# First-layer experts by pages: ranked pairs, scattered rows and dynamic weights in a two-layer mixture-of-experts kernel

## The chip, the core and the metric

The kernel runs on one core of one Trainium2 chip. The metric is the time of one execution on the device in microseconds (us). The engines are called PE (matrix products), DVE (vector), ACT (activations), POOL (GpSimd, which also issues the indirect DMAs) and SP (which issues the plain DMAs). Each runs its own queue strictly in order and waits on semaphores.

## The reference, cut to what matters

Eight batches of 512 tokens with 128 features pass through two layers, all in float32. Each layer is an attention whose result multiplies the output of a mixture of experts. The part that the change touches is the mixture of the first layer: 8 experts with hidden width 352, two experts chosen per token.

```
logits = xt @ Wg.T;  scores = softmax(logits)            # 8 experts
w, idx = top_k(scores, 2);  w = w / (w.sum() + 1e-20)
cw = zeros(T, E).at[arange(T)[:, None], idx].add(w)
h = silu(einsum('td,ehd->teh', xt, W1)) * einsum('td,ehd->teh', xt, W3)
out = einsum('teh,edh->ted', h, W2);  y = einsum('te,ted->td', cw, out)
```

The reference computes every expert for every token; with the weights `cw`, only two of the eight count. The second layer has 160 experts of width 64, eight chosen per token, and a shared expert.

## The kernel before

**Two stages.** The first stage runs the first layer, batch by batch, and also sorts the tokens of the second layer: for each of the 8 x 512 x 8 pairs of token and expert it finds a place in a DRAM table `rows`, and POOL scatters the normed rows there (L1182, 32 indirect DMAs of 128 rows for each batch, in 8 parts of 4). The second stage walks that table by pages of 128 rows, runs the experts of the second layer, stores the results in `y_rows`, gathers 8 rows for each token and finishes.

**The block of a batch** (`f0`) is one list of 88 positions, written out by hand in the table `STEPS`. Every engine walks the same list and does its share at each position, so the table sets the order on each queue. In the block of batch b the experts of batch b run, with the attention of batch b (`ATTENTION`, positions 32 to 87), the residual and the second layer's routing of batch b-1 (the `res` steps, positions 0 to 64), and the norm and routing of batch b+1 (`norm0a` to `cw0_T`). Blocks 2 to 6 are a loop.

**The experts before** are dense: the 8 x 352 hidden columns are cut into 22 units of 128. Each unit takes three float32 products of 128x128 by 128x512: gate (L790), up (L796) and down (L806). The router's weights are multiplied in through a broadcast of `cw0T` over the partitions (L774) and eight products with `xn0T` on DVE (L1566); a second DVE operation per unit multiplies gate and up (L1580). All 22 down products add into one bank, `ACC`.

**Around it.** `res_silu` (L1014, ACT) takes the sum out of `ACC`, `res_gate` (L1380) multiplies it with the attention, then come transposes, the residual, a norm, the second router, the choice of eight, ranks and places, up to `place_f`, which writes `idx` (L1512). POOL's scatter waits for `idx`. Before that, at the start, SP issues loads for all weights and then zeroes the first 192 pages of `rows` (L461), loads half of `wgz` (L465) and all of `wd_1` (L467).

Of the kernel before, what the change touches and what calls it, by code (L numbers as in the profile page):

```python
# [5 lines left out]
F32 = mybir.dt.float32  # L6
# [14 lines left out]
U0 = E0 * HID0 // P  # L21
# [3 lines left out]
LAG = 2  # L25
TERMS = 4
RH = 3
ITEMS = U0 + E0
# [4 lines left out]
Q = 4  # L33
# [18 lines left out]
    xn0_ready=1, xn0T_ps=1, xn0T_ready=1, lg0_ps=1, e0_in=1, e0_ready=1, cw0_ready=1, cw0T_ps=1, cw0T_ready=1,  # L52
    rot_ready=1,
# [4 lines left out]
    gT0_ready=1, pT0_ready=1, p0_ps=1, x1_ready=1, xn1_ready=1, xn1T_ps=1, xn1T_ready=1, lg1_ps=1,  # L58
# [3 lines left out]
    g_ps=U0, ring_ps=ITEMS, ring_read=ITEMS, silu_ready=U0, down_done=U0 - 1, acc_done=1,  # L62

    rsq_in=3, rsq_ready=3,

    x_loaded=16, xr_loaded=16, x1_stored=16, xn1T_stored=16, scattered=16 * T * TOPK1,

    dve_link=0, pool_link=T * TOPK1 // PART,
)
LINKS = dict(dve_link=135)  # L70
# [42 lines left out]
def first_unit(e):  # L113

    return e * HID0 // P


def segments(u):

    e = u * P // HID0  # L120
    edge = min(P, (e + 1) * HID0 - u * P)
    n = next(n for n in (128, 64, 32) if edge % n == 0)
    return [(p, p + n, e + (p >= edge)) for p in range(0, P, n)]


BROADCAST = {0: [1]}
for e in range(2, E0):
    BROADCAST.setdefault(first_unit(e) - 2, []).append(e)
ITEM_UP, ITEM_CW = {}, {0: 0}
for u in range(U0):  # L130
    ITEM_UP[u] = len(ITEM_UP) + len(ITEM_CW)
    for e in BROADCAST.get(u, []):
        ITEM_CW[e] = len(ITEM_UP) + len(ITEM_CW)
# [3 lines left out]
for t in range(T):  # L137
    for at, name in ((32 + 2 * t, "qkv0"), (33 + 2 * t, "rope"), (45 + 10 * t, "qk_T"), (46 + 10 * t, "qkT_copy"),
# [3 lines left out]
STEPS = {0: ["res_silu"], 1: ["res_gate"], 3: ["res_T"], 4: ["res_add"], 6: ["res_norm"], 9: ["res_r1"],  # L142
         11: ["xn1_T", "xn1T_copy", "norm0a"], 12: ["router1"], 13: ["probs1"], 14: ["norm0b"], 15: ["topk1a"],
         17: ["xn0_T"], 18: ["xn0T_copy", "topk1b"], 20: ["router0", "exp0", "topk1c"], 21: ["rank"],
         22: ["place_a"], 25: ["place_b"], 27: ["place_c"], 31: ["place_d"], 35: ["place_e"], 39: ["place_f"], 40: ["scatter"],
         44: ["table"], 50: ["topk0a"], 62: ["topk0b"], 75: ["cw0_T", "cw0T_copy"]}
LAST_STEPS = {0: ["res_silu"], 1: ["res_gate"], 3: ["res_T"], 4: ["res_add"], 6: ["res_norm"], 9: ["res_r1"],
              11: ["xn1_T", "xn1T_copy"], 12: ["router1"], 13: ["probs1", "topk1a"], 14: ["topk1b"], 15: ["topk1c"], 16: ["rank"],
              17: ["place_a"], 18: ["place_b"], 21: ["place_c"], 22: ["place_d"], 25: ["place_e"], 26: ["place_f"], 27: ["scatter"],
              30: ["table"]}  # L150
for table in (STEPS, LAST_STEPS):
# [3 lines left out]
    for at, names in ATTENTION.items():  # L155
        table.setdefault(at, [])[:0] = names
RES = {"res_silu", "res_gate", "res_T", "res_add", "res_norm", "res_r1", "xn1_T", "xn1T_copy", "router1", "probs1",
       "topk1a", "topk1b", "topk1c", "rank", "place_a", "place_b", "place_c", "place_d", "place_e", "place_f", "table", "weights_a", "weights_b", "scatter"}

PRE = {"norm0a", "norm0b", "xn0_T", "xn0T_copy", "router0", "exp0", "topk0a", "topk0b", "cw0_T", "cw0T_copy"}  # L160
# [37 lines left out]
SEAM = {-1: ["res_T"], 2: ["xn1_T"], 3: ["xn1T_copy"], 5: ["router1"], 6: ["probs1"], 10: ["rank"], 26: ["table_row"]}  # L198
# [76 lines left out]
def kind(name, t):  # L275

    return "res" if name in RES else "pre" if name in PRE else "att"
# [15 lines left out]
def build(nc, a, out):  # L293
    ctx, first = ExitStack(), ExitStack()
    with ctx:
# [10 lines left out]
        wff = keep("wff", [P, GZ // 2 + 3 * U0 * P])  # L306
        wgz = wff[:, 0:GZ]
        w1_0, w3_0, w2_0 = (wff[:, GZ // 2 + i * U0 * P:GZ // 2 + (i + 1) * U0 * P] for i in range(3))
        w2_0 = w2_0.rearrange("p (u d) -> p u d", u=U0)
# [1543 lines left out]
```

## Time and profile before

| what | value |
|---|---|
| median of 3 runs | 1345.73 us (1339.68 to 1346.12) |
| the profiled execution's own time | 1349.73 us |
| its span, first to last instruction | 1347.9 us |
| busy: PE, DVE, ACT, POOL | 1146.4, 932.9, 616.2, 555.6 us |
| first stage, up to the last sum taken from ACC | 779.1 us |
| second stage, from there to the end | 568.8 us |

The span is what the trace shows; the execution's own time has 1.8 us around it, and it lies 4.0 us above the median. In the first stage the blocks follow each other at an even pace, and `gT` (L1014) marks the same place in each. In the second stage POOL gathers most of the time.

### The profile page before, as it was taken

What the parts mean: (1) busy time and instruction counts of PE and PEld (TensorE: products, weight loads), DVE (VectorE), ACT (ScalarE), POOL (GpSimd) and SP (SyncE); (2) the same over time, 40 slices, a digit from 0 to 9 for tenths busy, and PEclk for the clock granted to TensorE, in tenths of its full rate; (3) what the DMA queues carried; (4) which work ended last, traced back from release to release, by engine and by line L of the source; (5) the groups of instructions that cost most, each with busy time, mean ns of one, the idle gap of its engine ahead of it and who ended that gap; (6) DMA issues with size and microseconds to landing.
All of it is one profiled execution on the core that took longest, in us unless ns stands there. A gap on an engine that the chain in (4) does not pass through costs nothing. (4 is left out here: it accounts for less than half of the span.)

```text
span 1347.9 us, 22134 instructions
## 1 busy us (share of the span) xinstructions
PE 1146.4 (85%) x6696; PEld 646.8 (48%) x6696; DVE 932.9 (69%) x2795; ACT 616.2 (46%) x1296; POOL 555.6 (41%) x606
## 2 busy tenths in 40 slices
PE   5999999999999998999989989898697796977720
PEld 2434343444434344343333457596576576766510
DVE  4546867868868768768767626443956968769774
ACT  2424324224323333233222357788676676776610
POOL 0000360350550541632523502436656555666564
PEclk9999999999999999999999989899898998988955
DMA  9963013013012112121159278776475665756512
GB/s 298 295 254 93 23 40 96 24 41 94 32 47 78 36 44 86 37 76 42 37 165 290 84 217 269 241 247 202 131 247 152 202 193 177 228 156 191 183 42 59
DMA packets 155288, 183.59 MB, mean 136 GB/s; under 512 B 16092, under 2 KB 103708, under 8 KB 154548
## 3 DMA queue, kind: packets, MB, share of 16 engines
q1 hardware_dynamic: 138804, 148.82, 34.5%
q0 software_dynamic: 16384, 33.59, 8.9%
q8 instruction: 44, 0.72, 0.2%
q14 instruction: 56, 0.46, 0.1%
HBM read 83.79 MB, written 98.57 MB: 135 GB/s over the span
## 5 line engine op out<-in xcount | busy, mean ns | idle before, releaser
L1218 POOL DMA_INDIRECT y<-y_rows,idxy x256 | 262.5, 1025 | 180.6 <-DMA y<-y_rows,idxy 91.9
L1182 POOL DMA_INDIRECT rows<-xn,idx x256 | 254.0, 992 | 87.9 <-issue 84.6
L1045 ACT ACTIVATE hs<-GY 128x512 f32<-128x512 f32 x176 | 105.1, 597 | 289.4 <-PE GY L790 289.2
L806 PE MATMUL ACC<-hs,wff 128*128 128x512 f32 x352 | 189.1, 623 | 0.0
L790 PE MATMUL GY<-xn0T,wff 128*128 128x512 f32 x352 | 185.0, 607 | 0.0
L1754 DVE SCALAR_TENSOR_TENSOR V<-y,w8all,V 128x128 f32<-128x128 f32 x232 | 82.5, 356 | 113.9 <-PE V L943 98.6
L1162 POOL TENSOR_TENSOR ppause<-neg_half 128x1 f32<-128x1 f32 x64 | 14.2, 223 | 339.8 <-DVE idx L1512 232.3
L838 PE MATMUL U<-ident,xg 128*128 128x128 f32 x576 | 96.7, 293 | 55.1 <-ACT xT L1062 49.3
L796 PE MATMUL B<-xw,wff 128*128 128x512 f32 (+2 forms) x304 | 101.9, 609 | 8.0 <-DVE hs L1580 8.0
L838 PEld LDWEIGHTS U<-ident,xg 128*128 128x128 f32 x576 | 67.7, 148 | 80.6 <-issue 62.9
L1363 DVE TENSOR_TENSOR att<-X,causal 128x512 f32<-128x512 f32 x128 | 82.4, 686 | 33.8 <-PE X L687 19.6
L790 PEld LDWEIGHTS GY<-xn0T,wff 128*128 128x128 f32 x352 | 62.8, 191 | 73.2 <-issue 72.5
L1580 DVE TENSOR_TENSOR hs<-hs,B 128x512 f32<-128x512 f32 x96 | 65.6, 683 | 40.5 <-ACT hs L1045 24.2
L806 PEld LDWEIGHTS ACC<-hs,wff 128*128 128x128 f32 x352 | 57.4, 190 | 74.9 <-issue 45.4
L1062 ACT ACTIVATE xT<-U 128x512 f32<-128x512 f32 x144 | 86.2, 598 | 14.6 <-PE U L838 14.6
L1580 DVE TENSOR_TENSOR hs<-hs,U 128x512 f32<-128x512 f32 x80 | 54.9, 686 | 54.5 <-PE U L796 27.1
L1528 DVE SCALAR_TENSOR_TENSOR terms<-pp,p 128x160 f32<-128x160 f32 x256 | 83.4, 383 | 0.8
L796 PE MATMUL U<-xw,wff 128*32 128x512 f32 (+2 forms) x272 | 83.7, 604 | 0.0
L1155 POOL TENSOR_TENSOR rs<-rs,neg_half 128x4 f32<-128x4 f32 x16 | 16.4, 1025 | 161.8 <-DVE rs L1256 161.8
L861 PE MATMUL B<-wff,xT 128*128 x512 | 74.6, 292 | 6.3 <-ACT h L1071 6.0
L1071 ACT ACTIVATE h<-B 128x256 f32<-128x256 f32 (+1 forms) x144 | 69.7, 484 | 15.8 <-PE B L861 12.9
L861 PEld LDWEIGHTS B<-wff,xT 128*128 128x128 f32 x512 | 67.1, 204 | 10.2 <-issue 10.0
(283 smaller groups left out, 2060.8 us busy)
## 6 DMA issues: line engine op xcount, KB each, us to landing
xg<-rows SPq DMA_DIRECT2D x144, 256.0 KB, 3.8
y_rows<-ys SPq DMA_DIRECT2D x144, 256.0 KB
rows<-zero SPq DMA_DIRECT2D x2, 12288.0 KB, 47.0
rows<-zero SPq DMA_DIRECT2D x6, 2048.0 KB, 9.5
wd<-in_wd SPq DMA_DIRECT2D x1, 5120.0 KB, 24.6
wff<-in_w SPq DMA_DIRECT2D x3, 1408.0 KB, 8.9
rows<-xn,idx POOLq DMA_INDIRECT x256
y<-y_rows,idxy POOLq DMA_INDIRECT x256, 3.5
```

What stands on the lines that cost most here:

```text
L790: nc.tensor.matmul(G[u % 2][:, :], w1_0[:, u * P:(u + 1) * P], xn0T[:], start=True, stop=True).then_inc(sem["g_ps"], 1)
L796: last = nc.tensor.matmul((U, B)[k % 2][p0:p1, :], w3_0[:, u * P + p0:u * P + p1], xw[:, e % 2, :], start=True, stop=True)
L806: nc.tensor.matmul(ACC[:, :], w2_0[:, v, :], hs[:, v % RH, :], start=(v == 0), stop=(v == U0 - 1))\
L838: last = nc.tensor.transpose(XT[:, q * P:(q + 1) * P], xg[:, k % RX, q, :], ident[:])
L861: last = nc.tensor.matmul(HP[:, q * P:(q + 1) * P], x, wgz[:, bass.ds(at[q], 2 * INTER)], start=True, stop=True)
L1045: nc.scalar.activation(hs[:, u % RH, :], G[u % 2][:, :], ACT.Silu).then_inc(sem["silu_ready"], 1)
L1062: nc.scalar.activation(xT[:, n % 2, :], XT[:, :], ACT.Copy).then_inc(two["xt_ready"], 1)
L1182: pool.indirect_dma_start(rows, bass.IndirectOffsetOnAxis(ap=idx[:, t * 8 + k:t * 8 + k + 1], axis=0), xn1[:, t, :], None)\
L1218: pool.indirect_dma_start(y8[:, i % RG, k, :], None, y_d[0:groups * Q * P, :], bass.IndirectOffsetOnAxis(ap=idxy[:, b, t * 8 + k:t * 8 + k ...
L1528: link(nc.vector.scalar_tensor_tensor(terms[:, k % TERMS, :], place[:, t, :], p8[:, t, k:k + 1], pr[:, t, :], ALU.is_equal, ALU.mult, accu ...
L1580: nc.vector.tensor_tensor(hs[:, u % RH, :], hs[:, u % RH, :], (U, B)[ITEM_UP[u] % 2][:, :], ALU.mult)\
L1754: ins = nc.vector.scalar_tensor_tensor(o, y[:, k, :], w, o, ALU.mult, ALU.add)
```

## The change

The dense experts are replaced by pages. Each token gives two pairs; 1024 pairs are ranked within their expert by products with `before` and `onesb` (`rank0`), 8 pages of 128 rows are fixed, one for each expert, and 7 more are given out as the counts want (`place0a` to `place0d`). POOL scatters the normed rows of a batch to `rows0` in DRAM by 8 indirect DMAs (`scatter0`), SP loads them back as pages (`xg0`), and PE transposes them. Each page takes three gate, three up and three down products of 128x128 by 128x128, the hidden width padded to 384. Pages beyond the eighth take weights that SP fetches by an expert number read from a register (`load_w0`, three buffers). The results go to `y0_rows`, and POOL gathers two rows for each token (`gather0`, 8 indirect DMAs) that ACT and DVE weigh and add (`res_comb`) in place of the sum in `ACC`. The block now has 90 positions, six to a page; four of the 15 pages of a batch run in the block before. The scatter of the second layer is split into parts 0 to 3, 4 to 6 and 7 and alternates two semaphores, so that a part waits for the part before the last. `wd_1` lends its space to the pages and is loaded after the last page. The output of the attention is no longer transposed back.

The diff, cut to what the prediction speaks of:

```diff
+STEPS = {0: ["res_comb"], 1: ["res_silu", "rank0"], 2: ["res_gate"], 3: ["res_add", "shift0"], 4: ["place0a"], 5: ["place0b"], 6: ["res_norm"],
+         7: ["place0c"], 9: ["res_r1"], 10: ["scatter0"], 11: ["xn1_T", "xn1T_copy"], 12: ["router1"], 13: ["probs1"], 14: ["place0d"],
...
+         44: ["table"], 48: ["rot"], 58: ["norm0a"], 60: ["scatter_b"], 61: ["norm0b"], 66: ["xn0_T"], 67: ["xn0T_copy"],
+         76: ["gather0", "router0", "exp0"], 77: ["scatter_c"], 79: ["topk0a"], 83: ["topk0b"]}
...
+NEW_PARTS = {"scatter": (0, 4), "scatter_b": (4, 7), "scatter_c": (7, 8)}
...
-            f0(0, True, {"att", "pre"})
-            f0(1, True, {"res", "att", "pre"})
-            with fori(2, NB - 1) as g:
...
+            f0(-2, {"pre1"})
+            f0(-1, {"pre1", "pre2"})
+            f0(0, {"att", "pre1", "pre2"})
+            f0(1, {"res", "att", "pre1", "pre2"})
+            with fori(2, NB - 2) as g:
...
+            clear(rows0, 0, PAGES0 + 1, "zeros0")
...
             clear(rows, 0, FIRST_PAGES, "zeros")
             sp.dma_start(wgz[:, 0:GZ // 2], a["wgz"][:, 0:GZ // 2]).then_inc(loaded["wg"], 16)
-            for t, n in ((wd_1, "wd_1"), (wgs, "wgs"), (wds, "wds")):
+            for t, n in ((wgs, "wgs"), (wds, "wds")):
...
+                if "pre2" in want:
+                    upto(sp, "scat0", (b + 2) * (16 * 2 * T))
+                    sp.dma_start(xg0, rows0_v).then_inc(r0["xg0_loaded"], 16)
...
+            def first_two(b, k, which, bank):
+
+                p = page_at(k)
+                x = xT0[:, p // Q % 2, p % Q * P:(p % Q + 1) * P]
+                for c in range(CH):
+                    if p < E0:
+                        w = (w1_0, w3_0)[which][:, p * HPAD + c * P:p * HPAD + (c + 1) * P]
+                    else:
+                        w = wdyn[:, (p - E0) % RW0, which * HPAD + c * P:which * HPAD + (c + 1) * P]
+                    last = nc.tensor.matmul(bank[:, c * P:(c + 1) * P], w, x, start=True, stop=True)
+                last.then_inc(r0[("g_ps", "up_ps")[which]], 1)
...
+            def s_gather0(t):
+
+                b = here[0]
+                upto(pool, "shift0_ready", b + 1)
+                upto(pool, "comb_ready", b)
+                for h in range(2):
+                    upto(pool, f"y0_st{h}", b * 32 + 32)
+                waited("pool_link")
+                for t in range(T):
+                    for k in range(2):
+                        pool.indirect_dma_start(y2[:, t, k, :], None, y0_d[:, :], bass.IndirectOffsetOnAxis(ap=idx0[:, t, k:k + 1], axis=0))\
+                            .then_inc(r0["took0"], 16)
...
+            def s_res_comb(t):
+
+                upto(dve, "took0", here[0] * 128)
+                upto(dve, "comb_in", here[0])
+                join()
+                for t in range(T):
+                    last = nc.vector.scalar_tensor_tensor(gT[:, t, :], y2[:, t, 1, :], w20[:, t, 1:2], gT[:, t, :], ALU.mult, ALU.add)
+                last.then_inc(r0["comb_ready"], 1)
```

**POOL's queue between two batches.** Before, the last part of a batch's scatter (`rows<-xn1,idx`, four DMAs) is followed by the reciprocal root of the next residual norm (`rs`) and of `r1`:

```order
L1162 TENSOR_TENSOR ppause<-neg_half 128x1
L1182 DMA rows<-xn1,idx 73728x128 x4
L1155 TENSOR_TENSOR rs<-rs,neg_half 128x4
L1155 TENSOR_TENSOR r1<-r1,neg_half 128x4
L1162 TENSOR_TENSOR ppause<-neg_half 128x1
```

Now the same place in the block, from the sixth part on:

```order
L1330 DMA rows<-xn1,idx 73728x128 x4
L1310 TENSOR_TENSOR ppause<-neg_half 128x1
L1368 DMA y2<-y0_rows,idx0 128x128 x8
L1310 TENSOR_TENSOR ppause<-neg_half 128x1
L1330 DMA rows<-xn1,idx 73728x128 x4
```

The gather of the first layer (`y2<-y0_rows`) stands behind seven of the eight parts of the scatter, and one part stands behind it.

**DVE's queue at a block's start.** Before, `pT` (the gating) stands behind two expert operations, and the residual `x1n` reads the transposed bank X0:

```order
L1580 TENSOR_TENSOR hs<-hs,B 128x512
L1566 TENSOR_TENSOR xw<-xn0T,U 128x512
L1380 TENSOR_TENSOR pT<-sT0,gT 128x512
L1580 TENSOR_TENSOR hs<-hs,B 128x512
L1566 TENSOR_TENSOR xw<-xn0T,U 128x512
L1386 TENSOR_TENSOR x1n<-xr,X0 128x512
```

Now (`w20` are the two weights of a token, `y2` the gathered rows; the row with ACC is the last page's product of gate and up):

```order
L1815 TENSOR_TENSOR wd_1<-wd_1,ACC 128x384
L1636 SCALAR_TENSOR_TENSOR gT<-y2,w20,gT 128x128 x4
L1642 TENSOR_TENSOR gT<-sT0,gT 128x512
L1648 TENSOR_TENSOR x1n<-xr,gT 128x512
L1437 BN_STATS st<-x1n 128x6 x4
```

The first operation of a block on DVE now reads what POOL gathered, and everything else of the block is behind it.

**SP's queue at the start.** Before:

```order
L446 DMA xs<-in_x 128x4x128
L461 DMA rows<-zero 128x192x128
L465 DMA wff<-in_wgz 128x7680
L467 DMA wd_1<-in_wd_1 128x10240
L467 DMA wgs<-in_wgs 128x64
```

Now (`rows0` is the first layer's table of pages):

```order
L508 DMA rows0<-zero 128x16x128
L512 DMA y0_rows<-zero 128x128
L496 DMA xs<-in_x 128x4x128
L508 DMA rows<-zero 128x192x128
L516 DMA wff<-in_wgz 128x7680
L518 DMA wgs<-in_wgs 128x64
L518 DMA wds<-in_wds 64x128
```

The next DMA of SP's queue is the load of the first pages, `xg0`; `wd_1` has left this place.

## Rows read from the trace of the kernel before

**Rows 1.** Source view of L1014, its eight executions
```profile
L1014 ACT ACTIVATE gT<-ACC x8: 597/597/598, 109.0 to 779.1; 128x512 f32<-128x512 f32 x8
```

**Rows 2.** Windows, one period in two parts: length, busy (instructions), clock, DMA share, GB/s
```profile
core 0: us, PE busy (x) PEld busy (x) DVE busy (x) ACT busy (x) POOL busy (x), PEclk, DMA share, GB/s
299.49:341.20 41.71, 39.26 (x139) 17.49 (x138) 35.24 (x123) 16.46 (x28) 4.99 (x6) 1.00 0.26 80
341.20:394.93 53.73, 51.86 (x276) 20.97 (x274) 38.20 (x141) 15.44 (x50) 32.08 (x39) 1.00 0.11 37
```

**Rows 3.** Lines of PE in one period: count, busy us, mean ns, idle before
```profile
L806 PE MATMUL ACC<-hs,wff 128*128 128x512 f32 x44 | 23.6, 622 | 0.0
L790 PE MATMUL GY<-xn0T,wff 128*128 128x512 f32 x45 | 23.5, 602 | 0.0
L796 PE MATMUL B<-xw,wff 128*128 128x512 f32 (+2 forms) x39 | 13.1, 602 | 1.1 <-DVE hs L1580 1.1
L796 PE MATMUL U<-xw,wff 128*32 128x512 f32 (+2 forms) x34 | 10.5, 604 | 0.0
```

**Rows 4.** Timeline of PE: two wide products, then a page's in stage two
```profile
303.29 1.02 PE L796 MATMUL B<-xw,wff 128*128 128x512 f32 x2
...
304.14 1.02 PE L790 MATMUL GY<-xn0T,wff 128*128 128x512 f32 x2
...
908.06 1.06 PE L861 MATMUL B<-wff,xT 128*128 x8
908.95 0.60 PE L872 MATMUL ACC<-ident,h 128*128 128x128 f32 x4
```

**Rows 5.** Lines of DVE in one period
```profile
L1580 DVE TENSOR_TENSOR hs<-hs,B 128x512 f32<-128x512 f32 x12 | 8.2, 683 | 4.0 <-ACT hs L1045 3.1 <-PE B L796 0.6 <-issue 0.3
...
L1566 DVE TENSOR_TENSOR xw<-xn0T,U 128x512 f32<-128x512 f32 x5 | 3.4, 682 | 4.0 <-PE U L774 4.0
...
L1261 DVE TENSOR_SCALAR xn<-xs,mv,rs 128x128 f32<-128x128 f32 x4 | 1.1, 342 | 0.0
...
L1358 DVE TENSOR_TENSOR states<-X,blockd 128x384 f32<-128x384 f32 x1 | 0.5, 548 | 0.0
...
L1294 DVE TENSOR_TENSOR sc<-e,sm 128x32 f32<-128x32 f32 x1 | 0.2, 192 | 0.0
```

**Rows 6.** Timeline: from the sum's silu to idx, and the scatter's first part
```profile
299.49 0.60 ACT L1014 ACTIVATE gT<-ACC 128x512 f32<-128x512 f32 x1 [1.06 <-PE ACC L806]
...
341.01 0.19 DVE L1512 SCALAR_TENSOR_TENSOR idx<-pos_q,pos_r 128x32 uint32<-128x32 int32 x1
...
342.05 1.03 POOL L1182 DMA_INDIRECT rows<-xn,idx  x1 [0.47 <-issue]
...
345.93 0.96 POOL L1182 DMA_INDIRECT rows<-xn,idx  x1 [0.30 <-issue]
348.31 0.19 POOL L1162 TENSOR_TENSOR ppause<-neg_half 128x1 f32<-128x1 f32 x1 [1.43 <-DMA rows<-xn,idx]
```

**Rows 7.** DMA issues of the page: the gather, median us to landing
```profile
y<-y_rows,idxy POOLq DMA_INDIRECT x256, 3.5
```

**Rows 8.** Timeline of SP at the start, start and us
```profile
19.61 0.51 SPq L461 DMA_DIRECT2D rows<-zero  x1
20.16 42.57 SPq L465 DMA_DIRECT2D wff<-in_wgz  x1
...
65.73 0.58 SPq L446 DMA_DIRECT2D xs<-in_x  x1
```

**Rows 9.** DMA view of 0 to 120 us (KB, us to landing), and tile xs
```profile
rows<-zero SPq DMA_DIRECT2D x1, 12288.0 KB, 45.8
...
wff<-in_wgz SPq DMA_DIRECT2D x1, 3840.0 KB, 55.9
...
DMA to landing us min/median/max: 23.8/23.8/23.8
```

**Rows 10.** Windows behind the seam, columns as in rows 2
```profile
784.00:785.00 1.00, 1.00 (x6) 0.67 (x6) 0.13 (x1) 0.00 (x0) 0.76 (x1) 0.50 0.76 137
...
802.00:805.00 3.00, 2.03 (x16) 1.68 (x16) 2.80 (x15) 2.18 (x5) 0.00 (x0) 0.56 0.62 209
```

More of the change, by code:

```diff
@@ new lines, in f0 @@
+                if "att" in want:
+                    load_w0(b, 5, es[2])
+                if "pre2" in want:
+                    upto(sp, "scat0", (b + 2) * (16 * 2 * T))
+                    sp.dma_start(xg0, rows0_v).then_inc(r0["xg0_loaded"], 16)
+                if "att" in want:
+                    load_w0(b, 6, es[3])
+                    store0(b, 7, 2)
+                if last:
+                    for i in range(WG_PARTS, 2 * WG_PARTS):
+                        load_wg(i)
+                if "pre1" in want:
+                    sp.wait_ge(*seen.next("xn0_ready"))
+                    if more_x:
+                        load(xs[:], x_v[b + 3], "x_loaded")
@@ new lines, in f0, with load_wg @@
+                if "att" in want:
+                    store0(b, 10, 3)
+                if "pre2" in want:
+                    es = weights0(ewn, range(RW0))
+                    for j in range(RW0):
+                        load_w0(b + 1, j, es[j])
+            def load_wg(i):
+                upto(sp, ("g_ps", "g_ps", "up_ps", "up_ps", "y0_ps")[i - WG_PARTS], page_count(NB - 1, 3))
+                part = slice(GZ * i // (2 * WG_PARTS), GZ * (i + 1) // (2 * WG_PARTS))
+                sp.dma_start(wgz[:, part], a["wgz"][:, part]).then_inc(loaded[f"wg{i}"], 16)
@@ new lines, in down0, with f0 @@
+            def down0(b, k):
+                p = page_at(k % PAGES0)
+                upto(pe, "h0_ready", page_count(b, k))
+                for c in range(CH):
+                    w = w2_0[:, p * CH + c, :] if p < E0 else wdyn[:, (p - E0) % RW0, 2 * HPAD + c * P:2 * HPAD + (c + 1) * P]
+                    last = nc.tensor.matmul(UP[k][:, HPAD:HPAD + D], h0[:, k % 3, c * P:(c + 1) * P], w, start=(c == 0), stop=(c == CH - 1))
+                last.then_inc(r0["y0_ps"], 1)
+            def f0(b, want):
+                ks = pages_of(b)
+                for s in range(SPAN0 * PAGES0):
+                    k, part = divmod(s, SPAN0)
+                    if isinstance(b, int) and b == 0 and s == SMALL_FROM:
+                        pe.wait_ge(loaded["small"], 16 * len(small))
+                    if isinstance(b, int) and b == -1:
+                        for at, n in ((SPAN0 * ks[0], "w1_0"), (SPAN0 * ks[0] + 2, "w3_0"), (SPAN0 * (ks[0] + 1) + 4, "w2_0")) if ks else ():
@@ L1171, in s_res_norm, with scatter @@
                 rsqrt(r1[:])
-            def s_scatter(t):
-                pool.wait_ge(*seen.next("idx_ready"))
-                waited("pool_link")
-                for part in range(T * TOPK1 // PART):
-                    if part:
-                        pool.wait_ge(sem["scattered"], seen.value("scattered", seen.count["scattered"] + 16 * PART * part))
-                        waited("pool_link")
+            def scatter(first_part, end):
+                for part in range(first_part, end):
+                    name = ("scattered", "scattered_b")[part % 2]
+                    if part > 1:
+                        pool.wait_ge(sem[name], seen.value(name, seen.count[name] + 16 * PART * (part // 2)))
+                    waited("pool_link")
                     for j in range(part * PART, (part + 1) * PART):
```

594 lines of the change are left out of this document (358 added, 236 removed).

## The prediction

> **What bounds the kernel now.** I began with the marker of each block, the silu that takes the summed experts: eight times between 109.0 and 779.1 us [rows 1], so a block takes (779.1 - 109.0)/7 = 95.7 us and the first stage ends at 779.1. The windows of one period show who sets that pace: PE is busy 39.26 + 51.86 = 91.1 us of 95.4, DVE 73.4, ACT 31.9, POOL 37.1, at the full granted clock [rows 2]. So PE bounds the first stage, nearly without gaps. The lines of PE say with what: 70.7 us of the busy time are the three wide products of 22 units [rows 3]. POOL idles for more than half a period, but its scatter is one long chain that begins when `idx` is written [rows 6]. That chain matters below.
>
> **What the change removes on PE.** Two wide products in a row begin 304.14 - 303.29 = 0.85 us apart [rows 4]. 22 x 3 x 0.85 = 56 us a batch go. A page is made of products with 128 columns: eight records, four products, take 908.95 - 908.06 = 0.89 us in the second stage [rows 4], 0.22 each. 15 pages x 9 x 0.22 = 30 us, and some 2 us for transposing 15 pages, 4 of them in about 0.5. PE has 32 us in place of 56 (the broadcasts, about 3, go too; the small ranking products, about 1, come): from 91 to about 65 us a batch. PE stops being the bound.
>
> **DVE.** 22 products of gate and up at 0.68 (15.0) and 8 scalings at 0.68 (5.5) go, with some 2 us of splitting the weights; 15 at 0.55 (8.2, the 384 wide row) come, four weighings of 128x128 at 0.34 (1.4), and 31 short operations of ranking and placing at 0.19 (5.9) [rows 5]. 73.4 - 22.5 + 15.5 = 66 us a batch. ACT stays near 33. POOL's work grows by 16 indirect DMAs. Their pitch is (345.93 - 342.05)/3 = 1.29 us [rows 6], so 21 us, while the alternating semaphores remove 1.43 us from each of seven waits [rows 6], 10 us. None of the four has as much as 75 us of work. By work alone a block would fall to about 70 us.
>
> **The new loop.** By dependence it doesn't. DVE's first operation of a block needs the rows gathered for this batch; `idx` comes out of that same block, some 40 positions later; POOL cannot start its scatter before; and the gather for the next batch stands behind seven of the eight parts of that scatter. So one period is A + B.
>
> A, from `idx` to the landing of the gather, on POOL: first DMA 342.05 - 341.01 = 1.0 us after `idx`. A part without the 1.43 us wait: 345.93 + 0.96 is its end, then about 0.2, 0.19 and 0.47, next part at 347.75, so 5.7 us a part [rows 6]. Seven parts are 39.9. A reciprocal root for the next norm stands between them, 1.3. Eight gathers begin 7 x 1.27 = 8.9 us apart and the last lands after 3.5 [rows 7]. A = 1.0 + 39.9 + 1.3 + 8.9 + 3.5 = 54.6 us.
>
> B, from the landing to `idx`, on DVE: before, silu to `idx` took 341.20 - 299.49 = 41.7 us, with DVE busy 35.2 and idle 6.5 [rows 2, 6]. In this stretch stand ten gate-up products and five scalings, 15 x 0.68 = 10.2 us, and the norm and first routing operations of the next batch, some 3 us (its four scalings alone are 1.1 [rows 5]); they go or move behind. Seven 384 wide products (3.9) and the 31 short ones (5.9) come: 35.2 - 13.2 + 9.8 = 31.8 busy. The idle time was made of round trips (rank, sigmoid with its table load, the rope's activation) that stay; I keep 5.5. Ahead of the silu ACT scales four tiles and DVE adds four, 2.5. B = 39.8.
>
> A + B = 94.4 us. The rest of a block on DVE (positions 40 to 89: 38.2 us busy now [rows 2], less 15 wide products at 0.68 and 2 of splitting, plus eight at 0.55 and 3 of norm, so 33) fits beside A, even though the next batch's norm at position 61 must wait for its reciprocal root behind four parts of the scatter, 25 us after `idx`; hs, masks and pages wait there with it. So the 26 us that PE gives up turn into waiting. I add 2.5 us a period for PE, which now has gaps and may run at half clock where DVE waits for it: 97 us, bounds 89 (idle in B and the clock's share both gone) and 105.
>
> **The start.** SP's queue is stuck in issuing `wgz` from 20.16 for 42.57 us behind 12288 KB of zeros [rows 8], and an `xs` load of 256 KB issued at 65.73 took 23.8 us to land because earlier transfers of the same queue were ahead of it [rows 8, 9]. Nobody needed it then. Now the first pages (`xg0`, 1 MB) are issued at that place, and PE's whole expert work waits for them. Zeroing `rows0` (1 MB at the clearing's 12288 KB in 45.8 us, 4 us) shifts all: `wgz` lands near 20.2 + 55.9 + 4 = 80, `xg0` at about 84 us. Four pages at a partly cold clock, interleaved with the next batch's router: 14 us. The block of batch 0 has no residual work: 32 us of pages and some 30 of attention and routing on PE with 3 of waiting, 65. Then combining, 2. First marker at 84 + 14 + 65 + 2 = 165 us in place of 109: +56 us. Bounds 155 and 175. The DMA page of the Trainium skill, "DMA: Bandwidth & Descriptors", section "Queues, rings and completion order", says that an SDMA engine takes the descriptors of one ring in order; the trace agrees, with the 23.8 us. If `xg0` could pass, the start would cost some 45 us less.
>
> **The end of stage one.** The last block has no next batch: no placing, no norm wait, -7 us. `wd_1` is issued when the last page is stored, about 25 us after `idx`; it has 30 us until the marker, and 5120 KB at the zeros' rate are 19, so it costs nothing; if the last pages come late it costs up to 10. Stage two begins with rows that the last part of the scatter wrote, behind the gather: +3 us.
>
> **Sum.** 165 + 7 x 97 - 7 + 3 + 568.8 = 1409 us of span against 1347.9. With the same 1.8 us around it 1411, and the median lay 4.0 us below the profiled time: 1407 us, +4.6%. Each microsecond of the period is 7 in the sum. The point of no change is a period of 97 - 61/7 = 88.2 us.
>
> **Rivals.** (1) PE's clock becomes the bound. Behind the seam, where PE had waited for rows from DRAM, it ran at a granted clock of 0.50 (1.2 GHz), and again at 0.56 after a wait for ACT [rows 10]. From silu to `idx` PE has some 21 us of work now (seven pages at 2 us, 7 us of attention and routing); at half clock this is 42, more than DVE's 32, and every round trip gets longer. B goes to 46 to 50, the period to 105, the time to 1407 + 56 = 1463. For it: DVE waits for PE at each page. Against: the second stage has gaps too and keeps a high clock when they are short. The page "TensorE: Matmul & The Clock Gate", part 1, calls the throttled clock the default state, which activity releases; by this rule PE's new waits work against the change, which is this rival; the trace agrees behind the seam. (2) The faster side: POOL's queue is quicker than its rows. The loop's price hangs on 35 indirect DMAs in A, each with 0.96 us of busy time and 0.30 of issue [rows 6]. If that 0.30 is not needed when DMAs are not awaited, A loses 10.5 us and the period is 86.5: 1407 - 73 = 1334. It decides from a pitch below about 1.03 us. Against: the gap stands between any two of the 128 rows' DMAs in the trace, awaited or not. (3) No change: DVE's stretch was paced by PE before, and its idle time vanishes with the clock's allowance, period 89, start at 160: about 1346.
>
> **Chances.** Forecast (period 91 to 101) 0.66, rival 1 0.16, rival 2 0.11, rival 3 0.07. The range 1350 to 1460 holds the forecast with both bounds of the start and most of rival 1. About 0.5% (7 us) is what a measurement of this kernel can tell from no change. Faster by more 0.11, within 0.07, slower 0.82.
>
> **What the profile after would show.** PE busy near 65 us a block and not the bound; the marker (now the silu of `gT`) first at 155 to 175 us and then every 97; DVE's first weighing of each block waiting for the gather `y2`, with POOL's DMAs back to back from `idx` on; `xg0` landing near 84. Wrong would be a period under 88 us, a gather that lands long before DVE reaches the block's start, or a first marker before 130. If the granted clock in the blocks is under 0.8, rival 1 has its part.

## The result and the profile after

| | us |
|---|---|
| the kernel before, median of 10 runs | 1346.37 |
| the changed kernel, median of 10 runs (lowest, highest) | 1399.81 (1391.79, 1402.67) |
| ratio, with its 95% interval | 1.0381 [1.0348, 1.0414] |
| predicted | 1407 (1350 to 1460), slower 0.82 |
| profiled execution of the changed kernel: span, own time | 1394.3, 1396.1 |

The change costs 3.8%; forecast was 4.6%. The page of the changed kernel, busy time and granted clock in 40 slices:

```profile
span 1394.3 us, 24696 instructions
...
PE 976.4 (70%) x7728; PEld 788.3 (57%) x7728; DVE 877.5 (63%) x2899; ACT 622.6 (45%) x1423; POOL 680.8 (49%) x750
...
PEclk9999989899899998998987759999898998989955
```

PE has 170 us less to do than before (1146.4) and the kernel is slower: the work went, waiting came. Where, the marker tells. Its source view, in the changed kernel ([rows 1] before):

```profile
L1138 ACT ACTIVATE gT<-gT x8: 629/629/630, 166.7 to 824.7; 128x512 f32<-128x512 f32 x8
L1642 DVE TENSOR_TENSOR gT<-sT,gT x8: 691/692/693, 167.4 to 825.4; 128x512 f32<-128x512 f32 x8
```

The first marker fits the forecast (165), and the mean step of (824.7 - 166.7)/7 = 94.0 us lies in its band of 91 to 101. But the seven steps are not alike. Taken from the timeline, L1642, which I use as the marker from here on (it starts 0.7 us behind the silu), starts at 167.38, 257.58, 349.54, 441.38, 533.47, 625.30, 714.34 and 825.35: six periods of 91.2 us on average, and a last one of 111.0.

Windows of one period (marker to `idx`, `idx` to the next marker, and both), to be held against [rows 2]:

```profile
core 0: us, PE busy (x) PEld busy (x) DVE busy (x) ACT busy (x) POOL busy (x), PEclk, DMA share, GB/s
349.54:387.22 37.68, 24.48 (x144) 20.64 (x144) 30.89 (x128) 10.90 (x26) 10.15 (x12) 0.86 0.46 138
387.22:441.38 54.16, 44.55 (x399) 34.62 (x397) 35.92 (x148) 21.79 (x69) 42.27 (x50) 0.94 0.41 135
349.54:441.38 91.84, 69.04 (x541) 55.27 (x541) 66.81 (x275) 32.69 (x95) 52.42 (x62) 0.91 0.43 136
```

No engine is busy for more than 69 of 91.8 us. The timeline of the same stretch shows the loop closing (start, duration, engine, line, and in brackets the idle time before and what ended it):

```profile
387.22 0.19 DVE L1775 SCALAR_TENSOR_TENSOR idx<-pos_q,pos_r 128x32 uint32<-128x32 int32 x1
...
388.24 0.98 POOL L1330 DMA_INDIRECT rows<-xn,idx  x1 [0.48 <-issue]
...
393.88 0.98 POOL L1330 DMA_INDIRECT rows<-xn,idx  x1 [0.16 <-issue]
...
409.16 1.05 POOL L1303 TENSOR_TENSOR rs<-rs,neg_half 128x4 f32<-128x4 f32 x1
410.24 1.11 DVE L1447 TENSOR_SCALAR xn<-xs,mv,rs 128x128 f32<-128x128 f32 x4 [4.11 <-POOL rs L1303]
...
421.05 0.33 SPq L528 DMA_DIRECT2D y_rows<-wd  x1
...
426.18 0.99 POOL L1368 DMA_INDIRECT y<-y_rows,idx  x1 [0.15 <-issue]
...
434.98 0.94 POOL L1368 DMA_INDIRECT y<-y_rows,idx  x1 [0.30 <-issue]
...
436.31 0.55 DVE L1815 TENSOR_TENSOR wd<-wd,ACC 128x384 f32<-128x384 f32 x1
...
437.70 1.28 ACT L1132 ACTIVATE gT<-y,w 128x128 f32<-128x128 f32 x4 [0.22 <-DMA y<-y_rows,idx]
...
479.17 0.19 DVE L1775 SCALAR_TENSOR_TENSOR idx<-pos_q,pos_r 128x32 uint32<-128x32 int32 x1
```

A, from `idx` to the gather's landing, is 437.70 - 387.22 = 50.5 us; B, from there to the next `idx`, 479.17 - 437.70 = 41.5. Their sum is the period, 92.0. But the rows hold more. DVE ends the operation ahead of its weighing at 436.31 + 0.55 = 436.9, 0.8 us before the gather has landed, and it had itself waited 4.1 us for POOL's reciprocal root; ACT, which weighs first, had been idle for only 0.22 us. SP issues the store of the last page at 421.05, 5.1 us before the gather starts; in e3 and e11 below, where POOL waits for that store, it lets POOL go 2.1 us after its issue, so it was there some 3 us ahead. Three chains end close together, and the prediction had named one.

The last block is another story. Timeline of SP, PE, DVE and POOL there, then the zeros' row from the list of DMAs in that stretch (KB, us from issue to landing):

```profile
722.08 0.43 SPq L508 DMA_DIRECT2D rows<-zero  x1
...
745.57 23.77 SPq L540 DMA_DIRECT2D wd<-in_w0e  x1
...
776.18 1.62 PE L879 MATMUL GY<-wd 128*128 128x128 f32 x6 [21.52 <-issue]
...
779.83 0.55 DVE L1815 TENSOR_TENSOR wd<-wd,B 128x384 f32<-128x384 f32 x1 [21.84 <-PE B L879]
...
803.87 0.19 POOL L1310 TENSOR_TENSOR ppause<-neg_half 128x1 f32<-128x1 f32 x1 [17.19 <-DMA y_rows<-wd]
```

```profile
rows<-zero SPq DMA_DIRECT2D x1, 12288.0 KB, 51.8
```

SP zeroes the last batch's 192 pages, 12 MB, right ahead of this block's dynamic weights. They land 51.8 us later, at 773.9; the weights come behind, PE stands for 21.5 us, the last page is late, and the gather starts 61.6 us after `idx` in place of 39.

And the start, as forecast: PE's first page, then SP's issues.

```profile
84.94 1.12 PE L867 MATMUL ACC<-ident,wd 128*128 128x128 f32 x4 [67.91 <-DMA wd<-rows]
```

```profile
24.73 44.05 SPq L516 DMA_DIRECT2D wff<-in_wgz  x1
...
70.74 0.60 SPq L568 DMA_DIRECT2D wd<-rows  x1
```

### The profile page after: what moved, and what is told of

It is laid out like the page before. It is cut to its first block and busy times, and to the rows that moved or that the text cites. A ratio compares the mean times of both kernels' runs of the same rounds, so it can differ in the third digit from the quotient of the medians.

```text
span 1394.3 us, 24696 instructions
## 1 busy us (share of the span) xinstructions
PE 976.4 (70%) x7728; PEld 788.3 (57%) x7728; DVE 877.5 (63%) x2899; ACT 622.6 (45%) x1423; POOL 680.8 (49%) x750
## 5 line engine op out<-in xcount | busy, mean ns | idle before, releaser
L1616 DVE TENSOR_TENSOR att<-X,causal 128x512 f32<-128x512 f32 x128 | 82.4, 685 | 55.3 <-PE X L789 28.6
L1173 ACT ACTIVATE wd<-GY 128x384 f32<-128x384 f32 x120 | 58.9, 491 | 114.6 <-PE GY L879 114.5
L1815 DVE TENSOR_TENSOR wd<-wd,B 128x384 f32<-128x384 f32 x56 | 30.9, 552 | 92.6 <-PE B L879 87.4
L1218 ACT ACTIVATE h<-B 128x256 f32<-128x256 f32 (+1 forms) x144 | 69.6, 484 | 17.8 <-PE B L976 14.4
L1005 PE MATMUL GY<-wd,hT 128*128 x512 | 72.2, 287 | 0.0
L1355 POOL DMA_INDIRECT rows<-xn,idx0n x64 | 62.3, 974 | 20.1 <-issue 20.1
L1368 POOL DMA_INDIRECT y<-y_rows,idx x64 | 61.4, 960 | 19.0 <-issue 18.7
L995 PE MATMUL GY<-wd,h 64*128 64x128 f32 x640 | 61.7, 314 | 9.2 <-ACT ys L1235 5.4
L1232 ACT ACTIVATE ys<-GY 128x512 f32<-128x512 f32 x80 | 47.8, 598 | 44.4 <-DMA y_rows<-ys 22.3
L879 PEld LDWEIGHTS GY<-wd 128*128 128x128 f32 x336 | 46.8, 206 | 36.9 <-issue 32.4
L867 PE MATMUL ACC<-ident,wd 128*128 128x128 f32 x120 | 20.1, 290 | 67.9 <-DMA wd<-rows 67.9
L1005 PEld LDWEIGHTS GY<-wd,hT 128*128 128x128 f32 x512 | 66.4, 203 | 1.2 <-issue 1.2
## 6 DMA issues: line engine op xcount, KB each, us to landing
wd<-in_wd SPq DMA_DIRECT2D x1, 5120.0 KB, 15.7
```

The costliest lines, as they stand in the source:

```text
L995: last = nc.tensor.matmul(gy[:, q % 2, q // 2 * P:(q // 2 + 1) * P], h[half, k % 2, q // 2 * P:(q // 2 + 1) * P], wd_1[half, e // 2 * D:(e ...
L1005: last = nc.tensor.matmul(gy[:, k % 2, q * P:(q + 1) * P], hT[:, d % 2, q * P:(q + 1) * P], wd_1[:, bass.ds(at[q], D)], start=True, stop=True)
L1218: nc.scalar.activation(h[:, k % 2, 0:w], HP[:, 0:w], ACT.Silu).then_inc(two["h_ready"], 1)
L1355: pool.indirect_dma_start(rows0, bass.IndirectOffsetOnAxis(ap=idx0n[:, t, k:k + 1], axis=0), xn0[:, t, :], None)\
L1616: nc.vector.tensor_tensor(att[:, g, :].rearrange("p (r i) -> p r i", r=4), (X0, X1)[g % 2][:, :].rearrange("p (r i) -> p r i", r=4), causa ...
```

## The experiments

All kernels but two (e8, e12) start from the changed kernel. The table gives the first marker (L1642 or its like), the mean of the next six periods, the last period, what follows the last marker, and the ratio of the times to the kernel before.

| kernel | first | six | last | rest | ratio [95%] |
|---|---|---|---|---|---|
| changed | 167.4 | 91.2 | 111.0 | 568.9 | 1.0381 [1.0348, 1.0414] |
| e1_start | 128.1 | 95.3 | 110.9 | 556.6 | 1.0259 [1.0211, 1.0307] |
| e2_last | 169.3 | 92.3 | 91.0 | 559.7 | 1.0233 [1.0177, 1.0288] |
| e3_gather | 168.3 | 92.1 | 117.3 | 564.8 | 1.0467 [1.0403, 1.0531] |
| e4_norm | 167.2 | 88.6 | 119.4 | 564.0 | 1.0304 [1.0242, 1.0366] |
| e5_all | 128.9 | 91.6 | 105.9 | 556.3 | 1.0061 [1.0029, 1.0093] |
| e6_all36 | 128.5 | 89.2 | 101.0 | 568.5 | 0.9894 [0.9854, 0.9934] |
| e7_pe | 174.8 | 92.8 | 114.2 | 569.0 | 1.0585 [1.0532, 1.0637] |
| e9_fix36 | 135.3 | 87.8 | 92.4 | 567.9 | 0.9794 [0.9756, 0.9832] |
| e10_fix35 | 136.2 | 88.6 | 96.0 | 567.8 | 0.9883 [0.9849, 0.9918] |
| e11_half | 167.8 | 86.6 | 108.4 | 557.5 | 1.0117 [1.0066, 1.0169] |

The rest varies between 556 and 569 us in kernels that hardly differ there; I have no cause for it, so I judge the first stage by its markers and the whole by the ratio, which rests on 4 to 12 runs of each kernel.

### The start

```diff
-            clear(rows, 0, FIRST_PAGES, "zeros")
-            sp.dma_start(wgz[:, 0:GZ // 2], ...)
...
             f0(0, {"att", "pre1", "pre2"})
+            clear(rows, 0, FIRST_PAGES, "zeros")
             f0(1, {"res", "att", "pre1", "pre2"})
+            load_half(0)
```

> The 12 MB of zeros and half of wgz (first half of the second stage's gate weights) leave the place ahead of the first pages: the zeros go behind batch 0's loads, wgz behind batch 1's and behind the loop, in two halves. Theory 'the start waits for the one queue of SP': xg0 lands near 40 us in place of 84, the first marker (DVE, gT times sT) comes 35 to 45 us earlier than 167.4, so near 125 to 130, the period of the loop stays near 91.9, the time falls by 35 to 45 us to about 1360 (ratio to the kernel before near 1.007). Rival 'what is put off collides later': the zeros then delay batch 1's dynamic weights, a block near 200 us gets longer by up to 20 us, and the time falls by 15 to 25 only. If the start did not hang on that queue, the marker stays at 167.

The first marker came at 128.1, 39.3 us earlier: the start did hang on SP's one queue. But the second block took 114.8 us in place of 90.2, and the ratio fell only to 1.0259 where I had expected 1.007. Its timeline:

```profile
157.61 1.04 POOL L1308 TENSOR_TENSOR rs<-rs,neg_half 128x4 f32<-128x4 f32 x1 [38.62 <-DMA rows<-zero]
158.69 1.12 DVE L1452 TENSOR_SCALAR xn<-x1n,mv,rs 128x128 f32<-128x128 f32 x4 [24.20 <-POOL rs L1308]
```

The rival had the right size and the wrong wait. Not the weights were late: POOL waits for the zeros at the block's start, long before its scatter needs them, and the reciprocal root stood behind that wait.

### The last block

```diff
             f0(NB - 3, {"res", "att", "pre1", "pre2"}, more_x=False)
+            clear(rows, LAST_DYNAMIC, half, "zeros7")
             f0(NB - 2, {"res", "att", "pre2"})
+            clear(rows, LAST_DYNAMIC + half, NJ - LAST_DYNAMIC - half, "zeros7")
             f0(NB - 1, {"res", "att"})
```

> The 12 MB of zeros for the last batch's pages, issued by SP at the start of block 7 ahead of its dynamic weights, go in two halves behind blocks 5 and 6. Theory 'the weights of block 7's pages queue behind the zeros': the last period (111.0 us in the changed kernel, the others 91.9) falls to 85 to 90, the time by 21 to 26 us to about 1376 (ratio to before near 1.021). Rival 'the two halves take the same from blocks 6 and 7': each gets longer by 5 to 10 us, and the time falls by less than 10. Rival 'block 7 is long for want of the clock' (its granted clock is 0.69 to 0.80): the last period stays above 100.

The last period fell from 111.0 to 91.0, the two before it rose (91.8 and 89.0 to 94.8 and 92.6). Taking the zeros away from the weights is worth 20 us in that block. The two blocks before give back 6.6 of them, and the last marker comes 11.0 us earlier (814.32 in place of 825.35). The ratio, 1.0233 where I had expected 1.021, says 20 us for the whole; in the profiles 9 of these lie in the second stage, for which I have no cause. The last block in the windows view, in the changed kernel and in e2:

```profile
714.34:825.35 111.01, 64.31 (x415) 47.80 (x415) 56.25 (x205) 25.05 (x80) 42.83 (x52) 0.70 0.82 268
723.37:814.32 90.95, 63.03 (x415) 45.52 (x415) 56.19 (x205) 24.89 (x80) 42.84 (x51) 0.74 0.56 198
```

The rival that named the clock falls: the period went down by 20 us with the granted clock still at 0.74. But 91.0 is no shorter than a middle block, though this block places nothing for a next batch. Marker to `idx` took 28.7 us here (about 38 in the middle blocks), `idx` to the next marker 62.2 (about 54). What lengthens this second part is not shown; the granted clock, 0.74 here and 0.91 in a middle block, is an untested candidate.

### The gather's place in POOL's queue

```diff
-NEW_PARTS = {"scatter": (0, 4), "scatter_b": (4, 7), "scatter_c": (7, 8)}
+NEW_PARTS = {"scatter": (0, 4), "scatter_b": (4, 5), "scatter_c": (5, 8)}   # e3_gather
+NEW_PARTS = {"scatter": (0, 3), "scatter_b": (3, 5), "scatter_c": (5, 8)}   # e4_norm
```

> The gather of the weighed rows moves ahead of two more parts of the scatter (parts 5 and 6 of 0 to 7 now follow it); a part took 5.3 us in the trace. Theory A (my prediction's: the period is idx to gather on POOL plus gather to idx on DVE, and nothing else): the period falls by 10.6 us to 81.3, the time by 7 x 10.6 = 74 us to about 1326. Theory B (in the trace of the changed kernel the last page is stored at 421.05 us, 5.1 us before the gather's first DMA, and DVE reaches its first weighing at 436.86, 0.6 us before the gather has landed, so three chains end together): the gather gains only some 3 us, DVE then goes on without its 2.7 us of idle time, the period falls by 2 to 3 us to about 89.5, the time by 12 to 20 us to about 1384.

> As e3_gather, and the reciprocal root of the next batch's norm stands behind three parts of the scatter in place of four, so that POOL has it when DVE asks (404.5 us in the trace; it came at 410.2, after 4.1 us of idle time on DVE). Theory A (POOL's chain alone): same as e3_gather or up to 1 us a period worse, since the parts ahead of the gather are as many. Theory B (DVE and the last page are a chain of their own, and it hangs on this root): the last page is stored some 4 us earlier and DVE reaches the weighing 4 us earlier, period near 85 to 86, 6 to 7 us below the changed kernel, time 1399 - 6 x 6.5 = about 1360.

e3 refutes the plain A + B: nothing was gained, and the middle periods grew to 93.8 to 94.7. Timeline of POOL, ACT and DVE in e3:

```profile
521.20 0.19 POOL L1310 TENSOR_TENSOR ppause<-neg_half 128x1 f32<-128x1 f32 x1 [6.77 <-DMA y_rows<-wd]
...
534.28 0.56 DVE L1815 TENSOR_TENSOR wd<-wd,ACC 128x384 f32<-128x384 f32 x1
...
535.81 1.28 ACT L1132 ACTIVATE gT<-y,w 128x128 f32<-128x128 f32 x4 [0.21 <-issue]
...
547.54 1.05 POOL L1303 TENSOR_TENSOR rs<-rs,neg_half 128x4 f32<-128x4 f32 x1
548.98 1.11 DVE L1447 TENSOR_SCALAR xn<-x1n,mv,rs 128x128 f32<-128x128 f32 x4 [2.33 <-DMA rows<-xn,idx]
```

The gather, free to go earlier, waits 6.8 us for the last page's store. ACT then waits for no landing at all ("issue"): DVE and ACT are last, in their own order. And three parts of the scatter now stand between the gather and the root of the residual norm, so that DVE waits for POOL and for the rows still being read: marker to `idx` took 40.5 us in place of 37.8. My theory B, too, had foreseen a gain of 2 to 3 us a period and missed this: what is moved behind the gather comes to stand ahead of the next root. It shows in the last period as well, which grew by 6.3 us in e3 and 8.4 in e4: there marker to `idx` took 36 us in place of 28.6.

e4 takes the 4.1 us wait for the norm's root away as well, and the six periods fall by 2.6 us, to 88.6. Right in sign, but less than half of the forecast's 6 to 7, for the same reason. `idx` to the weighing fell as hoped, to 45 to 48 us in the middle blocks where it had been 50.5; but marker to `idx` rose, to as much as 41.0 us, since the next root again stood behind three parts. The gather still waited 2.1 us for the last page. The rows (e4_norm, timeline of POOL):

```profile
504.67 0.19 POOL L1310 TENSOR_TENSOR ppause<-neg_half 128x1 f32<-128x1 f32 x1 [2.05 <-DMA y_rows<-wd]
...
530.77 1.05 POOL L1303 TENSOR_TENSOR rs<-rs,neg_half 128x4 f32<-128x4 f32 x1
```

### Half of the scatter left out

```diff
-                    for j in range(part * PART, (part + 1) * PART):
+                    for j in range(part * PART, (part + 1) * PART, 2):
```

> The changed kernel with every second row DMA of the second layer's scatter left out (this leaves out half of the rows of the second layer's experts): in each of seven parts ahead of the gather 2 x 1.27 us less, 17.8 us a block on POOL. Theory A (A + B on POOL and DVE alone): the period falls by 17.8 to 74, seven of them by 120 us. Theory B (the last page's store and DVE's own order end at nearly the same time as the gather): the root for the next norm comes when asked (4.1 us less), the gather waits for the last page, the period falls by 5 to 9 us to 83 to 87 and stays there, the time by 35 to 60 us.

17.8 us less work on POOL between `idx` and the gather gave 4.6 us a period. A POOL row of e11, at the gather, and ACT's row at the weighing behind it:

```profile
412.53 0.19 POOL L1310 TENSOR_TENSOR ppause<-neg_half 128x1 f32<-128x1 f32 x1 [4.29 <-DMA y_rows<-wd]
427.13 1.28 ACT L1132 ACTIVATE gT<-y,w 128x128 f32<-128x128 f32 x4 [0.22 <-issue]
```

POOL now waits for the last page, and earlier in the block 6.0 us for DVE to ask for the root. The last of its gathers starts at 422.13; if it lands 2.7 us later as in the changed kernel (an estimate), the rows are there 2.3 us before ACT weighs them. So the period stops at 86.6 because DVE and ACT come to the weighing in their own order, 427.13 - 381.78 = 45.4 us after `idx`, where they and the gather took 50.5 before. More speed on POOL would gain nothing.

Rival 2 of the prediction (a faster POOL queue) falls by its own condition: in the changed kernel a part's four DMAs start 1.27 us apart, (392.05 - 388.24)/3, with 0.30 us between two of them although nobody waits there. Its price is a different matter. It took 10.5 us off the period; by e11, where POOL itself ends up waiting, a shorter chain on POOL alone takes off 4.6 at most.

### PE's share

```diff
-                    last = nc.tensor.matmul(bank[:, c * P:(c + 1) * P], w, x, start=True, stop=True)
+                    for _ in range(2 - which):
+                        last = nc.tensor.matmul(bank[:, c * P:(c + 1) * P], w, x, start=True, stop=True)
```

> The changed kernel with each gate product of a page issued twice (45 more products a block at 0.22 us: PE has 10 us more of work a block, the results are the same). Rival 1 of my prediction (PE, at its lowered clock, is the bound or near it): the period grows by 8 to 10 us to 100 and more, the time by 60 to 70 us. Theory (PE is off the path but for the page that DVE waits for): the period grows by less than 3 us, the time by 5 to 20 us.

One period of e7 in the windows view:

```profile
359.50:453.41 93.91, 76.83 (x633) 63.86 (x633) 66.69 (x276) 33.29 (x95) 52.20 (x61) 0.93 0.42 133
```

PE has 7.8 us more in a block than the changed kernel's 69.0, and the six periods grow by 1.6 us; the span by 20.4, of which 7.4 at the start. PE is not the bound. By the ratios the whole is 27 us slower and by the medians 21, a little above the 5 to 20 that I had expected. Rival 1 falls: its period of 105 did not come, the granted clock was 0.91 and not under 0.8, and a fifth of PE's added work is what reaches the period. What the lowered clock itself costs in a round trip is not measured.

### The change's waits on two semaphores, alone in the kernel before

```diff
-                        pool.wait_ge(sem["scattered"], ... + 16 * PART * part))
+                    name = ("scattered", "scattered_b")[part % 2]
+                    if part > 1:
+                        pool.wait_ge(sem[name], ... + 16 * PART * (part // 2)))
```

> The kernel before, with nothing of the change but the scatter's waits on two semaphores in turn, so that a part waits for the part before the last one: 1.43 us less at each of seven waits on POOL. There PE is the bound (91.1 of 95.4 us) and POOL idles for more than half a period: no change, ratio 0.997 to 1.003. Rival: the end of the scatter frees xn1 and the last batch's rows sooner at the seam: 5 to 10 us less in all.

1345.97 against 1346.15 us, ratio 1.0003 [0.9974, 1.0032]: no change, as POOL is off the path there.

### Putting it together

> The mended start, last block and POOL order in one kernel: half of the first zeros behind the loads of batch -1 and half behind those of batch 0, wgz behind batch 1 and the loop, the zeros of the last batch's pages 32 pages a block from block 2 on, each behind its block's weights; POOL waits for zeros only ahead of scatter0 and no longer at the block's start (there e1_start had lost 24 us to a wait of 38.6); the POOL order of e4_norm (3 parts, root, 2 parts, gather, 3 parts). Theory B (three places of queueing, each worth what its own run showed, and adding up): first marker near 128, seven periods near 88 with none over 92, stage one ends near 745, time about 1316 to 1322, ratio to the kernel before near 0.98. Rival 'DMA bandwidth' (the moved 12 + 8 + 12 MB take it back wherever they go): periods of 92 and more, time 1340 to 1360, no faster than before.

> As e5_all, with one part of the scatter more ahead of the gather (3, root, 3, gather, 2). In e4_norm POOL waited 2.1 us for the last page's store ahead of the gather, and then the root for the residual norm came 4.9 us late behind the three parts that follow. Theory B (the loop closes over last page, gather, what follows it on POOL, root): the gather starts some 3 us later, the root comes some 2 us earlier in the block, period 86 to 88, 0 to 2 us below e5_all. If POOL's chain from idx to the gather alone counted (theory A), the period would grow by 5.3 us a block against e5_all, 37 us in all.

e5_all was to be 2% faster than the kernel before and is 0.6% slower. Its start is right (128.9, and the next period is 85.8: no collision). Its middle periods are not 88 but 91 to 95, and its last is 105.9: 4 MB of zeros stand ahead of the last page's store. SP in e5_all, then POOL:

```profile
454.75 9.58 SPq L508 DMA_DIRECT2D rows<-zero  x2
464.59 7.33 SPq L496 DMA_DIRECT2D xs<-in_x  x1
472.04 1.33 SPq L530 DMA_DIRECT2D y_rows<-wd  x1
...
477.99 0.29 POOL L1317 TENSOR_TENSOR ppause<-neg_half 128x1 f32<-128x1 f32 x1 [6.26 <-DMA y_rows<-wd]
```

The rival "bandwidth" was near in size, but it is again the place in the queue, as e10 shows below. e6_all36, with one part less behind the gather, has the root earlier (marker to `idx` about 38 us in place of 40.1 to 43.2) and periods of 89.2 (86 to 88 expected): faster than the kernel before, 0.9894 [0.9854, 0.9934]. By A + B alone it had to be 5.3 us a block slower than e5_all; it is 2.4 faster.

```diff
+            clear(rows, 0, E1 * 4 // 5, "zeros")                 # behind f0(-1)
+            clear(rows, E1 * 4 // 5, FIRST_PAGES - E1 * 4 // 5, "zeros")   # behind f0(0)
...
+                    if not isinstance(b, int) or b > 1:          # where the block's own zeros stand
+                        clear(rows, (b - 2) * MORE_PAGES + LAST_DYNAMIC, MORE_PAGES, "zeros7")
...
-                if last:
-                    for i in range(WG_PARTS, 2 * WG_PARTS):
-                        load_wg(i)                               # now in the slots of stage two
```

> As e6_all36, with what moved zeros and weights still hit taken away: each block's zeros (now 4 MB from block 2 on) stand where the changed kernel has its 2 MB, ahead of the dynamic weights and right behind the marker, in place of ahead of the last page's store; the second half of wgz is loaded in the first slots of the second stage and no longer ahead of block 7's last page; four fifths of the first static pages' zeros go behind batch -1's loads, the rest behind batch 0's. Theory B (what stands on SP's queue ahead of the last page's store sets when the gather may start): the last period falls from 101.0 to 88 to 91, the others from 88.9 to 87 to 88.5, first marker 128 to 130, the time by 10 to 16 us to about 1316 to 1320. Rival 'bandwidth': the same bytes hit dynamic weights and rows of the second stage instead, less than 5 us in all.

> As e9_fix36, with two parts of the scatter between root and gather in place of three (the order of e4_norm). Theory B: without zeros ahead of the store the period is e4_norm's 88.3, within 1 us of e9_fix36; the time within 6 us of it. If the 5.2 us of e5_all's longer periods (93) did not come from the zeros, the periods stay at 91 to 95 and the time at 1340.

e9_fix36: 1319.55 us, ratio 0.9794 [0.9756, 0.9832], 2.1% faster than the kernel before and 5.7% (0.9794/1.0381) than the changed one. Of the 72 us of span, 32 come at the start, 20 in the six periods and 19 in the last. Its first marker is 5 us later than forecast: 8 MB of zeros stand ahead of a page's store, SP is held there for 14.5 us, and ACT waits for that store to land. In its middle, ACT waits for nothing but its own order. Timeline of SP and ACT in e9_fix36:

```profile
42.19 0.43 SPq L508 DMA_DIRECT2D rows<-zero  x1
60.39 14.54 SPq L530 DMA_DIRECT2D y_rows<-wd  x1
...
79.15 0.28 ACT L1187 ACTIVATE wd<-U 128x128 f32<-128x128 f32 x1 [5.76 <-DMA y_rows<-wd]
...
486.45 1.28 ACT L1137 ACTIVATE gT<-y,w 128x128 f32<-128x128 f32 x4 [0.21 <-issue]
```

e10_fix35 has the order of e5_all with the zeros at their old place: periods of 88.6 in place of 91.6. With the same bytes moved, POOL's wait for the last page's store fell from 5.4 to 7.8 us in the middle blocks of e5_all to between 2.1 and 3.1, so the 3 us a block are put down to the zeros' place. The two kernels differ in more than that, in where POOL waits for the zeros and in when the second half of `wgz` is loaded, and neither was tested alone. It is 13 us slower than e9_fix36, where I had expected 6 at most; the six periods give 5 of them and the last one 4.

> The kernel before, with e9_fix36's moves of zeros and wgz alone: four fifths of the first static pages' zeros at their old place, the rest and wgz behind batches 0 and 1 and the loop, the zeros of the last batch's pages 32 pages a block. Theory (these loads stand in nobody's way there, since PE bounds the first stage and no page or weight of it comes over SP's queue during a block): no change, ratio 0.996 to 1.004; then what e9_fix36 is faster by comes with the paged experts. Rival (the moved loads would have helped the kernel before as well, at its start or seam): 5 to 20 us less, ratio 0.985 to 0.996, and that much of e9_fix36's gain is not the change's.

The kernel before with the same moves of zeros and `wgz`: 1345.06 against 1343.05 us, ratio 1.0005 [0.9975, 1.0036]. It has nothing to gain from them. One move of e9_fix36 is not in this run: the second half of `wgz`, put off to the second stage. With that left open, what e9_fix36 is faster by comes with the pages.

## Why the prediction was right, and where it was not

The sum was 1409 us of span; the trace has 1394.3. That it is so near is luck in good part, since two errors of opposite sign met: with the silu as marker, +1.7 at the start, six periods at 91.2 and not 97 (-35.0), the last at 111.0 and not 90 (+21.0), and the rest 569.6 and not 571.8 (-2.2): together -14.5.

**Bounds and work: right.** PE stopped being the bound, with 69.0 us a block (forecast 65; what part the granted clock of 0.91 has in the difference was not measured). DVE has 66.8 (66), ACT 32.7 (33).

**The start: right.** `xg0` had landed by 84.9 (84), and from there to the marker it took 81.8 us (14 + 65 + 2 = 81; only their sum was checked). e1 then showed that 39 us of it are the queue's, where I had said some 45.

**"One period is A + B": the place was right, the sizes off, and the exclusiveness wrong.** A was 50.5 and not 54.6: a part took (425.81 - 388.24 - 1.05)/7 = 5.2 us where I had built 5.7 from before's row with its gaps, and the last gather landed within 2.7 and not 3.5. B was 41.5 and not 39.8; DVE's busy time in it, 30.9, fits (31.8), but from the first weighing to the marker it took 3.7 us and not 2.5, and 6.8 of the 37.7 us from marker to `idx` were idle and not 5.5. The 2.5 us added for the clock had no place left in the sum: A and B as measured make up the period. What failed is that a microsecond off A is one off the period: two more chains, DVE's and ACT's order with the wait for the root, and the last page's store, are only 0.2 to 3 us shorter in the rows, and e3 and e11 show them take over. Rival 2 was priced by this mistake. I had even written that the norm's root waits behind four parts and that hs, masks and pages wait with it, and then called it hidden "beside A".

**"The last block ... -7": wrong, by 27 us.** It was 19.8 us longer than a middle block, and with the zeros gone (e2) still no shorter than one. The step counted what the last batch lacks and did not look at what its SP queue holds. Its 12 MB of zeros were in the kernel before as well, and harmless there: no weight of a block came over that queue, and e12, which moves them, changes nothing. For the start I had drawn on the section "Queues, rings and completion order" of the Trainium skill's page "DMA: Bandwidth & Descriptors" (an engine takes a ring's descriptors in order). The trace of the last block agrees with it as the start does: weights issued from 745.57 on came behind zeros that landed at 773.9. I should have asked that question of every large transfer ahead of `load_w0`, not of one.

**`wd_1` hidden: right.** Issued at 803.67, it took 15.7 us, and the marker came at 824.7.

**Rivals.** 1 fell with e7. 2 fell with e11. 3, no change at a period of 89: the six periods came to 91.2, near it, but only in part for the reason I had given there. The allowance for the clock was not needed, but DVE's idle time did not vanish, and the larger part, 4.1 us, is that A was shorter. The last block's zeros took back much of what this gave.

Held against the kernel before, by the silu's marker, the account of the two profiled spans is: +57.7 us at the start, 6 x (95.7 - 91.2) = -27 in the middle, +15.3 in the last period, +0.8 behind it, together +46. So the changed kernel is not slower in its loop, which gains 4.6 us a block; its waits keep that gain far from the 26 that a block of about 70 us would give. It is slower by what happens at the two ends: pages that wait for zeros and `wgz` at the start (39 us of the 57.7, e1) and weights that wait for zeros in the last block (20 us, e2). Both are matters of order in one queue. Neither mend alone gave its full sum (the ratio fell by 1.2 and by 1.5 points), because what is moved stands ahead of something else. With both and POOL's order mended in e9_fix36 the same change is 2.1% faster than the kernel before.

## What to carry to other kernels

When a change turns data that were resident into data that are loaded within a loop, look at every large transfer of the same queue, at the start, in the loop and in the peeled last block: what hurt nobody before now stands ahead of something that is awaited. When a loop through several engines sets the time, list all chains that end at the same operation and how much shorter each is; removing work from the longest gains only that difference, and what is moved behind an awaited DMA stands ahead of the next one. A wait placed early "to be safe" (POOL's, for zeros at a block's start) costs nothing until the thing awaited moves.

## What I had not expected of the hardware

**A stuck issue.** SP was held for 23.77 us in issuing one load of 576 KB (745.57) behind the 12 MB. It is SP's time too: the page store behind it in the program went out only at 769.39. Its data were there by 753.2 at the latest, since ACT's last copy of a page before it ran from 752.90 for 0.27 us.

**The granted clock's row after a long pause.** PE did nothing from 17 to 84.9 us. The windows then show a granted clock of 1.00 from the first product on (behind the seam of [rows 10] they did show 0.50), but the products themselves were slow at first. Windows and timeline of PE in the changed kernel:

```profile
84.90:87.00 2.10, 1.29 (x5) 0.92 (x6) 0.00 (x0) 0.89 (x2) 0.00 (x0) 1.00 1.02 395
87.00:90.00 3.00, 3.00 (x15) 3.00 (x16) 0.00 (x0) 2.07 (x3) 0.00 (x0) 1.00 0.74 296
```

```profile
86.83 1.62 PE L879 MATMUL GY<-wd,wff 128*128 128x128 f32 x6 [0.78 <-ACT wd L1167]
88.24 1.06 PE L691 MATMUL X<-ident,xn 128*128 128x128 f32 x4
89.09 1.49 PE L879 MATMUL B<-wd,wff 128*128 128x128 f32 x6
90.38 1.01 PE L879 MATMUL GY<-wd,wff 128*128 128x128 f32 x6
91.22 0.83 PE L879 MATMUL U<-wd,wff 128*128 128x128 f32 x6
```

Six records took 88.24 - 86.83 = 1.41 us at 86.8, 90.38 - 89.09 = 1.29 at 89.1 and 91.22 - 90.38 = 0.84 at 90.4, all at "1.00". The Trainium skill, "TensorE: Matmul & The Clock Gate", part 1, has the slow clock as the default that activity releases; the durations fit it, the clock's column does not show it here. After a pause I would read products, not that column.
